# An mLSTM layer over eight batches: from one loop pass per batch to common gate rows, a decay matrix built by TensorE, and a pipeline over the batches

## The edit

Instead of eight passes there is one. x and ctx are loaded whole, on two queues (SyncE's and ScalarE's), ahead of the weights. The layernorm and the turning are done for all 16 tiles. The gates of all batches lie on 128 partitions (four strips of 32, two halves of 256 columns), so the chain over the gate rows runs once, on 512 columns. TensorE adds up the exponent of the decay, with the causal mask as a product with the identity, in PSUM, and ScalarE takes its exp straight from there, for all batches and heads in eight steps. Then comes a pipeline: in one step VectorE weights the scores of batch i, finishes batch i-3 and normalizes batch i-2, while TensorE multiplies. The one-time product for a later bias moves behind this part. The core of the diff, with buffers, semaphores and most removed lines left out:

```diff
+        ctx_all = V64s[:, 0:B * NT * D].rearrange("p (i d) -> p i d", d=D)
+        V33 = values_of_heads[:, 0:B * NT * 132].rearrange("p (i h c) -> p i h c", h=4, c=33)
+        gate_rows = OT[:, :, :].rearrange("p (k a) s -> p k (a s)", k=4)
+        gate_cols = expert[:, 0:128].rearrange("p (k a h) -> p k a h", k=2, a=2)
+        bias_rows, bias_of_row = expert[0:4, 128:256], expert[:, 256:258]
+        wide = [late[:, B * S:B * S + 6144], PX[:, :, :].rearrange("p a s -> p (a s)")[:, 0:3072], mix[:, 0:3072]]
+        decays = [T.rearrange("p (b h s) -> p b h s", h=4, s=384) for T in wide]
+        decay_of = [(0, b) for b in range(4)] + [(1, 0), (1, 1), (2, 0), (2, 1)]
+        weighted = [T.rearrange("p (h s) -> p h s", h=4) for T in (qk[:, 0:6, :].rearrange("p a s -> p (a s)"), V64s[:, 0:1536])]
+        selector = c("sel4").rearrange("p (h s) -> p h s", h=4)
...
-            sp.dma_start(C[:, :], consts_in).then_inc(setup["consts_loaded"], 16)
             for b in range(B):
                 sp.dma_start(x_all[:, b * NT:(b + 1) * NT, :], x_in[b].rearrange("(t p) d -> p t d", p=P)).then_inc(setup["x_loaded"], 16)
-            sp.dma_start(ctxs[:, :, :], ctx_in[0].rearrange("(t p) d -> p t d", p=P)).then_inc(setup["ctx_loaded"], 16)
+            sp.dma_start(W[:, 0:n_small], weights_in[:, 0:n_small]).then_inc(setup["small_loaded"], 16)
             sp.dma_start(mixD[:, 0:1024], causal_in).then_inc(setup["causal_loaded"], 16)
-            sp.dma_start(W[:, 0:n_first], weights_in[:, 0:n_first]).then_inc(setup["weights_loaded"], 16)
+            sp.dma_start(W[:, n_small:n_first], weights_in[:, n_small:n_first]).then_inc(setup["weights_loaded"], 16)
...
-            with sp.Fori(0, B - 1) as b:
-                sp.wait_ge(done["ctx_turned"], 1)
-                sp.wait_ge(done["l0_rows"], 1)
-                sp.dma_start(ctxs[:, :, :], tokens(ctx_in, b + 1)).then_inc(setup["ctx_loaded"], 16)
-                let_go()
...
-            with pe.Fori(0, B) as b:
...
+            pe.wait_ge(setup["consts_loaded"], 16)
+            pe.wait_ge(setup["ctx_loaded"], 16 * B)
+            for g in range(4):
+                for i in range(4):
+                    mm = pe.transpose(bank[4 + g][:, i * P:(i + 1) * P], ctx_all[:, 4 * g + i, :], ident)
+                mm.then_inc(done["ctx_turned"], 1)
+            turn_all_ln()
+            pe.wait_ge(setup["setup_dve"], SETUP_DVE)
+            pe.wait_ge(done["ctxT_ready"], 4)
+            pe.wait_ge(done["ln_yT"], 4)
+            for which in range(2):
+                for g in range(2):
+                    for part, T in enumerate((yT_all, ctxT_all)):
+                        for j in range(4):
+                            pe.matmul(bank[4 + which][strip(j), g * S:(g + 1) * S], gate_cols[:, part, which, :], columns_of(T, 4 * g + j),
+                                      start=part == 0, stop=part == 1)
+            pe.matmul(bank[6][:, 0:2], bias_rows, w("l0_bias", 4), start=True, stop=True).then_inc(done["l0_gates"], 1)
+
+            for n in range(8):
+                g, h = n // 4, n % 4
+                outs = [bank[4 * (n % 2) + j] for j in range(4)]
+                row = lambda k, j, a, z: gate_rows[strip(j), k, g * S + a:g * S + z]
+                if n == 0:
+                    pe.wait_ge(done["l0_rows"], 1)
+                if n >= 2:
+                    pe.wait_ge(done["l0_decay"], n - 1)
+                for j in range(4):
+                    pe.matmul(outs[j][:, 0:S], selector[strip(j), h, :], row(2, j, 0, S), start=True, stop=False)
+                for j in range(4):
+                    pe.matmul(outs[j][:, S:384], selector[strip(j), h, :], row(2, j, P, S), start=False, stop=False)
+                for a in range(3):
+                    for j in range(4):
+                        pe.matmul(outs[j][:, a * P:(a + 1) * P], row(0, j, a // 2 * P, a // 2 * P + P), selector[strip(j), h, :], start=False, stop=False)
                 for t in range(NT):
-                    mm = pe.transpose(MISC[:, t * P:(t + 1) * P], y[:, t, :], ident)
+                    for j in range(4):
+                        mm = pe.matmul(outs[j][:, t * S:t * S + P], ident_bf[:, :], causT[:, t, t * P:(t + 1) * P], start=False, stop=t == NT - 1)
+                mm.then_inc(done["l0_spread"], 1)
+            pe.wait_ge(done["l0_decay"], 8)
+            for g in range(2):
                 for t in range(NT):
+                    mm = pe.transpose(bank[7][:, (2 * g + t) * P:(2 * g + t + 1) * P], gate_rows[:, 3, g * S + t * P:g * S + (t + 1) * P], ident)
+            mm.then_inc(done["l0_cols_turned"], 1)
+
+            for i in range(B + 1):
+                if i >= 1:
+                    pe.wait_ge(done["l0_cm"], 2 * i)
+                if i < B:
+                    q, k = columns_of(yT_all, i), columns_of(ctxT_all, i)
+                    for h in range(4):
+                        pe.matmul(bank[h][:, 0:S], k[strip(h), 0:P], q[strip(h), :], start=True, stop=True)
+                    for h in range(4):
+                        mm = pe.matmul(bank[h][:, S:384], k[strip(h), P:S], q[strip(h), P:S], start=True, stop=True)
+                    mm.then_inc(done["l0_qk"], 1)
+                b = i - 1
+                if b >= 0:
+                    if b == 0:
+                        pe.wait_ge(done["l0_values_placed"], 2)
+                    if b >= 2:
+                        pe.wait_ge(done["l0_normed"], b - 1)
                     for t in range(NT):
+                        for h in range(4):
+                            o = bank[4 + b % 2][:, t * 132 + h * 33:t * 132 + h * 33 + 33]
+                            if t == 0:
+                                mm = pe.matmul(o, weighted[b % 2][:, h, 0:P], V33[:, 2 * b, h, :], start=True, stop=True)
+                            else:
+                                pe.matmul(o, weighted[b % 2][:, h, P:S], V33[:, 2 * b, h, :], start=True, stop=False)
+                                mm = pe.matmul(o, weighted[b % 2][:, h, S:384], V33[:, 2 * b + 1, h, :], start=False, stop=True)
                     mm.then_inc(done["l0_h"], 1)
+            end_of_batch(pe)
+
+            pe.wait_ge(setup["weights_loaded"], 16)
+            for e in range(E):
+                mm = pe.matmul(MISC[0:E, 0:D], w("l1f_vb")[:, e * E:(e + 1) * E], w("l1f_ow")[:, e * D:(e + 1) * D],
+                               start=e == 0, stop=e == E - 1)
+            mm.then_inc(setup["setup_pe"], 1)
...
+            act.dma_start(C[:, :], consts_in).then_inc(setup["consts_loaded"], 16)
+            for b in range(B):
+                act.dma_start(ctx_all[:, b * NT:(b + 1) * NT, :], ctx_in[b].rearrange("(t p) d -> p t d", p=P)).then_inc(setup["ctx_loaded"], 16)
...
-            with act.Fori(0, B) as b:
...
+            act.wait_ge(setup["ctx_loaded"], 16 * B)
+            for g in range(4):
+                act.wait_ge(done["ctx_turned"], g + 1)
+                act.activation(ctxT_all[:, 512 * g:512 * (g + 1)], bank[4 + g], ACT.Copy).then_inc(done["ctxT_ready"], 1)
+            act.activation(V33[:, :, :, 0:32], ctx_all.rearrange("p i (h d) -> p i h d", h=4), ACT.Copy).then_inc(done["l0_values_placed"], 1)
+            copy_all_ln()
+            f = gate_rows[:, 2, :]
+            act.wait_ge(done["l0_absf"], 1)
+            act.activation(f, f, ACT.Exp, scale=-1.0).then_inc(done["act_step"], 1)
+            act.wait_ge(done["act_step"], 1)
+            act.activation(f, f, ACT.Ln, bias=1.0).then_inc(done["l0_softplus"], 1)
+            act.wait_ge(done["ln_turned"], 4)
+            for n in range(8):
+                g, h = n // 4, n % 4
+                act.wait_ge(done["l0_spread"], n + 1)
+                D01, D23 = (decays[0][:, 2 * i:2 * i + 2, h, :] if g == 0 else decays[1 + i][:, :, h, :] for i in range(2))
+                if n % 2 == 0:
+                    act.activation(D01, ST[0][:, :, 0:384], ACT.Exp)
+                    act.activation(D23, ST[1][:, :, 0:384], ACT.Exp).then_inc(done["l0_decay"], 1)
+                else:
+                    act.activation(D01, PAIR[:, :, 0:384], ACT.Exp)
+                    act.activation(D23[:, 0, :], VO[:, 0:384], ACT.Exp)
+                    act.activation(D23[:, 1, :], MISC[:, 0:384], ACT.Exp).then_inc(done["l0_decay"], 1)
+            act.wait_ge(done["l0_cols_turned"], 1)
+            T = bank[7][:, :].rearrange("p (g t j i) -> p g t j i", g=2, t=NT, j=4)
+            for g in range(2):
+                for t in range(NT):
+                    act.activation(floor[:, 4 * g:4 * g + 4, 4 * t:4 * t + 4], T[:, g, t, :, 0:4], ACT.Exp).then_inc(done["l0_expm"], 1)
+            end_of_batch(act)
...
-            with pool.Fori(0, B) as b:
...
+            pool.memset(V33[:, :, :, 32:33], 1.0).then_inc(done["l0_values_placed"], 1)
+            ln_rstd(0, tiles=B * NT)
+            for b in range(B):
+                pool.wait_ge(done["l0_hstat"], b + 1)
```

(140 more changed lines are left out.)

105 lines of the change are left out of this document (8 added, 97 removed), and 2 rows, old and new, of the table WEIGHTS.

## What the kernel has to compute

```python
gate_input = jnp.concatenate([q, k, v], axis=-1)
igate = gate_input @ ig_kernel + ig_bias
fgate = gate_input @ fg_kernel + fg_bias
...
log_fg = jax.nn.log_sigmoid(fg)
cums = jnp.concatenate([jnp.zeros((B, NH, 1), log_fg.dtype), jnp.cumsum(log_fg, axis=-1)], axis=-1)
fg_mat = cums[..., :, None] - cums[..., None, :]
mask = jnp.tril(jnp.ones((S + 1, S + 1), bool))
fg_mat = jnp.where(mask, fg_mat, -jnp.inf)[..., 1:, 1:]
log_D = fg_mat + ig[..., None, :]
max_log_D = jnp.max(log_D, axis=-1, keepdims=True)
D = jnp.exp(log_D - max_log_D)
qk = jnp.einsum('bnsd,bntd->bnst', qh, kh) / jnp.sqrt(jnp.float32(DH))
C = qk * D
normalizer = jnp.maximum(jnp.abs(C.sum(-1, keepdims=True)), jnp.exp(-max_log_D))
h = jnp.einsum('bnst,bntd->bnsd', C / (normalizer + EPS_BACKEND), vh)
...
hn = (h - mean) * jax.lax.rsqrt(var + NORM_EPS) * outnorm_weight
```

## Where the time went without the edit

| what | before |
| --- | --- |
| time, median of 3 (lowest to highest) | 3088.06 us (3066.25 to 3092.61) |
| profiled execution: its own time, its span | 3072.36 us, 3070.6 us |
| busy share of PE, DVE, ACT, POOL | 82%, 58%, 38%, 27% |
| chain that ended last, by engine | PE 70%, DVE 14%, issue 6%, POOL 5%, ACT 3%, DMA 1% |
| granted TensorE clock, whole span | 0.896 of full speed |

### One profiled run, no edit

One profiled execution on the slowest core, in us unless ns is written; L12 is line 12 of the kernel. 1 busy time (PEld: TensorE's weight loads), 2 busy tenths in 40 slices (PEclk: granted clock), 3 DMA queues, 4 the chain that ended last, 5 costly groups with the idle time before them and its releaser, 6 DMA issues.

```text
span 3070.6 us, 63626 instructions
## 1 busy us (share of the span) xinstructions
PE 2502.8 (82%) x26400; PEld 1602.3 (52%) x26400; DVE 1771.9 (58%) x4341; ACT 1177.6 (38%) x1706; POOL 818.2 (27%) x801
## 2 busy tenths in 40 slices
PE   3343466998986996899999999999997787698999
PEld 2222234767774553455555555555554455365776
DVE  2433494544426776677777777777774555564111
ACT  1111133322222332355555555555553423134333
POOL 0111144222224553333333333333331100321000
PEclk7555589999987998899999999999998888798999
DMA  2000043222121010000000000000000000100000
GB/s 102 3 3 3 0 137 140 75 57 86 54 63 33 24 29 4 2 4 2 4 2 4 4 2 4 2 5 2 4 2 1 1 1 8 49 2 1 1 8 7
DMA packets 71393, 72.10 MB, mean 23 GB/s; under 512 B 51024, under 2 KB 64336, under 8 KB 68688
## 3 DMA queue, kind: packets, MB, share of 16 engines
q1 hardware_dynamic: 71120, 68.15, 7.0%
HBM read 43.90 MB, written 24.25 MB: 22 GB/s over the span
## 4 chain that ended last, share of the span: by engine, by line
PE 70%; DVE 14%; issue 6%; POOL 5%; ACT 3%; DMA 1%; SPq 0%; POOLq 0%; DVEq 0%; ACTq 0%; PEldq 0%; another core or an unknown queue 0%
PE turned L476 11%; PE values L454 10%; PE pair L419 5%; PE pair L1441 4%; PE turned L1423 4%; PE misc L548 3%; PE turned L480 2%; PE values L798 2%; PE misc L575 2%; PE turned L781 2%; PE misc L529 2%; PE turned L486 2%; PE misc L512 1%; POOL rstd L1634 1%; PE pair L435 1%
## 5 line engine op out<-in xcount | busy, mean ns | idle before, releaser
L622 DVE TENSOR_REDUCE negM<-pair 128x2 bf16<-128x512 f32 x1152 | 745.3, 692 | 315.5 <-PE pair L419 246.9
L588 ACT ACTIVATE PX<-turned 128x1024 f32<-128x1024 f32 (+1 forms) x640 | 606.6, 999 | 540.3 <-PE turned L480 324.8
L476 PE MATMUL turned<-qk,kf 32*128 32x256 f32 (+1 forms) x5120 | 362.0, 396 | 8.2 <-ACT PX L588 3.2
L454 PE MATMUL values<-PX,values_of_heads 128*32 128x256 f32 (+1 forms) x4608 | 359.6, 385 | 0.3 <-ACT PX L588 0.3
L742 POOL TENSOR_TENSOR qk_bf<-mix,head_mask 128x1024 bf16<-128x1024 f32 x80 | 151.6, 1895 | 490.4 <-ACT mix L597 422.1
L476 PEld LDWEIGHTS turned<-qk,kf 32*128 32x128 f32 x5120 | 236.2, 185 | 83.7 <-issue 45.7
L419 PE MATMUL pair<-kf_bf,qk_bf 32*128 32x256 bf16 x2048 | 228.1, 273 | 8.0 <-DVE negM L622 6.1
L725 POOL TENSOR_TENSOR qk<-mix,head_mask 128x1024 f32<-128x1024 f32 x80 | 154.1, 1927 | 121.2 <-PE turned L480 108.2
L419 PEld LDWEIGHTS pair<-kf_bf,qk_bf 32*128 32x128 bf16 x2048 | 96.6, 93 | 128.5 <-DVE negM L622 67.1
L894 DVE TENSOR_REDUCE negM<-pair 128x2 bf16<-128x512 f32 x128 | 82.8, 692 | 115.0 <-PE pair L768 115.0
L2066 DVE SCALAR_TENSOR_TENSOR V64s<-pair,gates_all,V64s 128x128 f32<-128x128 f32 x128 | 36.1, 345 | 183.3 <-PE pair L1441 183.3
(11 more groups left out here) (401 smaller groups left out, 4397.1 us busy)
## 6 DMA issues: line engine op xcount, KB each, us to landing
values_of_heads<-relay_on SPq DMA_DIRECT2D x16, 576.0 KB, 4.6
relay_mixed<-mix SPq DMA_DIRECT2D x8, 640.0 KB, 3.0
PX<-relay_mixed SPq DMA_DIRECT2D x8, 640.0 KB, 4.5
relay_on<-late SPq DMA_DIRECT2D x4, 1152.0 KB, 5.2
relay_on<-mix SPq DMA_DIRECT2D x4, 1152.0 KB, 5.2
relay_v<-V64s SPq DMA_DIRECT2D x4, 1040.0 KB, 5.5
relay_v<-late SPq DMA_DIRECT2D x4, 1040.0 KB, 5.7
V64s<-relay_v SPq DMA_DIRECT2D x4, 1040.0 KB, 8.1
```

Of the source, the lines that this page charges most:

```text
L454: mm = pe.matmul(outs[r], V8[:, v % 2, t, 4 * r + ORDER[k], :], source[:, t * S:(t + 1) * S - q0], start=first, stop=last and not A.gp is ...
L476: pe.matmul(outs[t][r], kf[u % 2][strip(r), t * P:(t + 1) * P], qm[u % 2][strip(r), ORDER[k], first[t]:S], start=t == 0, stop=False)
L588: act.activation(PX[:, slot:slot + 2, 0:cols], ST[half][:, :, 0:cols], ACT.Exp, scale=8 ** -0.5).then_inc(done["ex_exped"], 1)
L622: ins = dve.tensor_reduce(M, PAIR[:, i, :].rearrange("p (t s) -> p t s", t=NT), X_AXIS, ALU.max, negate=True)
```

## On the chip

Run time went down by 7.2%.

| what | before | after |
| --- | --- | --- |
| time, median (lowest to highest) | 3077.15 us, 4 runs (3056.87 to 3092.61) | 2851.60 us, 4 runs (2845.98 to 2856.13) |
| ratio, 95% interval | | 0.9276 (0.9235 to 0.9316) |
| profiled execution: its own time, its span | 3072.36 us, 3070.6 us | 2845.98 us, 2844.2 us |
| granted TensorE clock, whole span | 0.896 | 0.92 |

What follows compares the result with a forecast made beforehand. The prediction took the mLSTM as bound by latency, not by an engine: 11 + 14 + 4 + 11 + 19 + 53 + 13 = 125 us at its end, 239 us less; with 230 taken off, 2856 us, range 2828 to 2890.

Steps and rivals of the forecast that it cites:

- The strongest way to a slower end: Parts behind the mLSTM, 2692 us at clock 0.94: a denser start costing a tenth of the clock adds about 290 us.
- start: Start of the mLSTM: x no longer waits for the large weights, so layernorm begins near 11 us instead of 21.73.
- layernorm and turning: Start of the mLSTM stage: 16 tiles, the same work as that from 364.45 to 378.29, thus 14 us.
- gate products: mLSTM prologue, products of the gates: 4 us.
- gate rows: mLSTM prologue: four scans instead of two, seven passes over 512 columns and two table loads, about 11 us.
- decay matrix, its products: mLSTM prologue: eight steps of TensorE products, about 2.3 us each, 19 us, with ScalarE's exp beside it.
- pipeline, filling and draining: End of the mLSTM: VectorE's 6.7 us a batch, eight are 53 us, and filling and draining add 13 us.
- The allowance for unseen waits: mLSTM stage: waits between engines eat 5 to 15 us of the 239 us gained, so 230 is taken off.

## Review

### Why the prediction was right

**The main cause.** The mLSTM layer was a chain of dependent steps that ran eight times, 42.8 us each, with every engine idle most of the time (TensorE, the busiest, was busy for 131.65 of 342.72 us). After the change its first half, the prologue (layernorm, gates, gate rows and decay matrix), runs once for all batches, and its second half overlaps. The kernel went from 3077.15 to 2851.60 us, and in the traces the layer from 342.7 to 122.5 us. With the overlap taken out again, so that the batches follow one another behind the common first half, the kernel took 2905.56 us. So overlap is worth 54 of the 226 us, and the rest, about 172 us, came with the common prologue and an earlier start. The stages in the traces agree: a pass needed 27.1 us up to its weighting, 217 us in eight, and the changed kernel needs 53.3 us once (11.71 to 64.99), after a start 10 us earlier.

**Why sharing is cheap.** On VectorE the number of rows does not count: an operation on 4 rows of 256 columns took 0.41 us and one on 128 rows of 256 took 0.42, both in the kernel before. The number of columns does: 512 took 0.69. The first row is of the kernel before, the second of the changed one:

```profile
79.22 0.41 DVE L1833 TENSOR_TENSOR PX<-PX 4x256 f32<-4x256 f32 x1
```

```profile
38.18 0.69 DVE L1833 TENSOR_TENSOR OT<-OT 128x512 f32<-128x512 f32 x1
```

Eight batches' gate rows on 128 partitions are 512 columns, so the chain over them takes 9.9 us once, where it took 6.7 us in each pass. The Trainium skill ("VectorE: DVE Perf Modes", the section on the TRN2 errata) gives for an addition of two fp32 tensors a fixed part and a part by columns, 691 ns at 512 columns; the trace agrees, with 0.69 us for the operations of 128 rows and 512 columns. With gates, gate rows and decay matrix run in two halves of four batches each, the chain over the gate rows took 6.6 and 6.4 us: half the columns cost two thirds of the time. The whole second pass cost about 5 us on the same number of elements (7.2 us measured from the gate rows on, of which 2.0 are gate products that otherwise lie ahead of them).

That alone does not make up the gain: each of the other seven passes had cost 23 us, (217 - 53.3)/7. The rest of what the prologue gained comes from the batches no longer waiting for each other inside it. For the decay matrix a run shows it: with its exponents and its mask made by the old operations, but for all batches in one stream, it took 27.9 us from the gate rows to the first weighting, where eight passes took 89. For the layernorm, the turning and the gate products (19.9 us once, 74 in eight passes) it is read from the stages, and no run tried it alone.

**What was not the cause.** The change also moved the decay matrix and its mask to TensorE. With the mask put back on GpSimd, for all batches in one stream, the layer was, from its gate rows on, 4.5 us shorter, not longer: GpSimd masked for 22 us beside the other engines. With the exponent's additions put back on VectorE as well, it was 4.4 us longer than with the change. In that last run TensorE's granted clock was 0.50 from the gate rows to the first weighting, where it is 0.87 in the changed kernel's decay matrix, so a higher clock there is not the cause either.

**The rest of the kernel.** The strongest way to a slower end, in the prediction, was a lower TensorE clock in the later parts, put at about 290 us for a tenth (2692.3 divided by 0.9 gives 299 more). They took 2696.06 us at a granted clock of 0.93, after 2692.30 at 0.94. It did not happen.

**The terms of the sum.** The prediction put the layer's end at 125 us and set aside 5 to 15 us for waits that it could not see; the end was measured at 133.6 us (the last addition to x) and the start of the next part at 134.2 us. The 230 us were taken off the median of three runs, 3088.06 us; against the later median of four, 3077.15, the kernel became 225.6 us faster.

| term | predicted | measured |
| --- | --- | --- |
| start | 11 | 11.7 |
| layernorm and turning | 14 | 14.3 (to 25.97) |
| gate products | 4 | 5.65 |
| gate rows | 11 | 9.9 |
| decay matrix, its products | 19 | 18.4 |
| pipeline, filling and draining | 66 | 73.6 (60.0 to 133.6) |

Two smaller terms were off. The prediction counted two loads of ScalarE's function tables among the gate rows; one of 1.28 us lies there (at 33.98), the other in the decay matrix (at 45.55). The gate products ran at a mean granted clock of 0.71; at 1.00, in three other runs, they took 4.07 us, the predicted 4.

Two things in the last term were off. The prediction named VectorE, at 6.7 us a batch, as what bounds the pipeline. In the trace TensorE bounds it, busy for all of a step's 6.85 us at a granted clock of 0.50, and VectorE is busy for 6.04. That the number still came out is luck. With TensorE's work in a step cut from 6.85 to 2.18 us (values and weighted scores in bf16) a step took 6.77 us, and what set it was not VectorE's work, 6.02 us, but a loop of VectorE's finishing and normalizing with its wait for GpSimd's reciprocal root. That wait, 2.11 us, happens to be about as long as the weighting, 1.95 us, that the prediction had counted in its place. And filling and draining take 18.8 us (73.6 less eight steps of 6.85), not 13. In the drain the weighting is gone but a batch still costs 6.77 us, because VectorE then waits for GpSimd, as this timeline of the changed kernel shows:

```profile
123.33 1.67 POOL L1641 TENSOR_TENSOR rstd<-rstd,minus_half 128x8 f32<-128x8 f32 x1
125.03 0.42 DVE L1858 TENSOR_TENSOR gv<-gv,mv 128x256 f32<-128x256 f32 x1 [2.11 <-POOL rstd L1641]
...
130.09 1.67 POOL L1641 TENSOR_TENSOR rstd<-rstd,minus_half 128x8 f32<-128x8 f32 x1
131.79 0.43 DVE L1858 TENSOR_TENSOR gv<-gv,mv 128x256 f32<-128x256 f32 x1 [2.11 <-POOL rstd L1641]
```

The two rows of each engine lie 6.76 us apart, with 2.11 us of VectorE's waiting in between. The allowance for unseen waits covered the 7.6 us by which this term was too small (73.6 less 66).

### What to carry to other kernels

Where a loop's pass has every engine idle for most of its time, price the chain of one pass, not the engines' busy times, and ask which part of it all batches could run through together: here that gave three quarters of the gain (with a start 10 us earlier), and overlapping what remained gave one quarter. Work with few rows that costs by its columns is best laid across the partitions for all batches at once. Before moving a step to another engine, ask whether it will still be waited for when the batches come as a stream: here that choice was worth only about 4 us either way.

### What the runs showed that was not expected

Two queues loading at once did not deliver at once. After the change x, on SyncE's queue, had landed by 11.7 us, but the last of ctx, issued on ScalarE's queue from 1.2 us on, landed at 17.8 us, and in the five other runs of kernels with this loading at 19.4 to 23.1 us. ScalarE's copies of the turned ctx and then of the values stand ahead of those of the turned x, so the gates begin later when ctx lands later: at 25.97 us with ctx at 17.80, at 30.22 with ctx at 22.04 (the run without overlap). Which of the transfers issued beside it held ctx back was not tried.

TensorE's granted clock stayed at 0.50 (1.2 GHz) from the first weighting to the end of the layer, also in the steps in which TensorE was busy without a gap, while the decay matrix just before, with TensorE busy for 18.00 of 18.44 us, ran at 0.87. The pipeline's limit on TensorE, 6.85 us a step, is therefore one at the lower of its two clocks.
